# The second lifts of a generated convolution moved from GpSimd to TensorE, and a short feed-forward piece of 20 instead of 24 products

**Profile.** How to read it: one execution, slowest core, us unless ns; L and a number is a source line. 1 busy time by engine, 2 the same in 40 slices (tenths; PEclk the granted TensorE clock), 3 DMA queues, 4 the chain that set the end, 5 groups by cost and what they waited for, 6 DMA issues and landing times.

```text
span 174.8 us, 2467 instructions; the slowest of 8 cores (173.3 to 174.8 us)
## 1 busy us (share of the span) xinstructions
PE 165.1 (94%) x928; PEld 133.9 (77%) x928; DVE 77.1 (44%) x196; ACT 52.2 (30%) x92; POOL 76.5 (44%) x85
## 2 busy tenths in 40 slices
PE   6599989999999999999999999999999999999980
PEld 6498658889788888888888888887788899976520
DVE  7767989156514421304040404324263385483550
ACT  6332295005214314417131313110600000527740
POOL 8487880009933484391625446960020000450053
PEclk9858999999999999999999999999999999999999
DMA  4589937844499975315030000000016437360023
GB/s 103 172 241 292 296 115 192 226 199 119 113 266 333 246 281 181 115 65 180 11 128 0 0 0 0 0 4 0 0 40 195 118 107 179 96 202 33 0 84 156
DMA packets 15243, 22.24 MB, mean 127 GB/s; under 512 B 1824, under 2 KB 10656, under 8 KB 14976
## 3 DMA queue, kind: packets, MB, share of 16 engines
q1 hardware_dynamic: 10912, 12.98, 25.4%
q10 hardware_dynamic: 3680, 7.01, 12.8%
q0 software_dynamic: 640, 2.10, 3.5%
HBM read 15.01 MB, written 3.15 MB: 104 GB/s over the span
## 4 chain that ended last, share of the span: by engine, by line
PE 85%; DVE 6%; DMA 2%; ACT 2%; issue 1%; POOLq 1%; POOL 1%; ACTq 0%; SPq 0%; DVEq 0%
PE bank L925 17%; PE bank L926 17%; PE bank L924 17%; PE bank L851 11%; PE bank L1151 5%; PE bank L657 3%; DMA style<-in_style 2%; PE bank L561 2%; PE bank L1166 2%; PE bank L562 2%; PE bank L1025 1%; ACT z_hi L872 1%; DVE taps L614 1%; PE bank L555 1%; PE bank L1182 1%
## 5 line engine op out<-in xcount | busy, mean ns | idle before, releaser
L920 POOL TENSOR_TENSOR u_lo<-raw,u_hi 128x1024 fp32r<-128x1024 f32 (+1 forms) x11 | 26.5, 2414 | 43.6 <-ACT d_hi L914 30.4
L1309 DVE TENSOR_TENSOR hid<-hid,bank 128x512 f32<-128x512 f32 (+1 forms) x11 | 7.6, 687 | 57.2 <-PE bank L926 57.2
L926 PE MATMUL bank<-z_hi,u_lo 128*128 128x512 f32 (+1 forms) x84 | 32.7, 390 | 0.0
L924 PE MATMUL bank<-z_hi,u_hi 128*128 128x512 f32 (+1 forms) x84 | 32.7, 389 | 0.0
L925 PE MATMUL bank<-z_lo,u_hi 128*128 128x512 f32 (+1 forms) x84 | 32.7, 389 | 0.0
L851 PE MATMUL bank<-taps,xin 128*126 128x128 f32 (+1 forms) x192 | 23.4, 275 | 0.0
L851 PEld LDWEIGHTS bank<-taps,xin 128*126 128x126 f32 (+1 forms) x192 | 22.4, 190 | 0.7 <-issue 0.4
L925 PEld LDWEIGHTS bank<-z_lo,u_hi 128*128 128x128 f32 (+1 forms) x84 | 15.6, 185 | 3.6
L924 PEld LDWEIGHTS bank<-z_hi,u_hi 128*128 128x128 f32 (+1 forms) x84 | 15.6, 185 | 3.5
L926 PEld LDWEIGHTS bank<-z_hi,u_lo 128*128 128x128 f32 (+1 forms) x84 | 15.6, 185 | 3.5
L1232 ACT ACTIVATE hid<-bank 128x512 f32<-128x512 f32 (+1 forms) x11 | 6.6, 598 | 37.9 <-PE bank L926 33.7
(11 more groups left out here) (163 smaller groups left out, 240.2 us busy)
## 6 DMA issues: line engine op xcount, KB each, us to landing
raw<-in_gu ACTq DMA_DIRECT2D x7, 512.0 KB, 5.2
raw<-in_dn ACTq DMA_DIRECT2D x7, 256.0 KB, 5.8
raw<-in_gu SPq DMA_DIRECT2D x3, 512.0 KB, 8.4
taps<-taps SPq DMA_DIRECT2D x8, 192.0 KB, 3.4
taps<-taps SPq DMA_DIRECT2D x4, 288.0 KB, 3.3
xin<-in_xc SPq DMA_DIRECT2D x1, 1024.0 KB, 7.8
res<-in_xr SPq DMA_DIRECT2D x1, 1024.0 KB, 5.4
x_rows<-res SPq DMA_DIRECT2D x4, 256.0 KB, 2.0
```

Source lines behind the costliest of these rows:

```text
L920: last = G.tensor_tensor(low, src, high.bitcast(F32), ALU.subtract)
L924: MM(dst, a_hi, b_hi, start=first, stop=False)
L926: return MM(dst, a_lo, b_hi, start=False, stop=final)
L1309: V.tensor_tensor(hid[0:m, c % 2, :], hid[0:m, c % 2, :], pair(c)[1][0:m, :], ALU.mult).then_inc(S.mul_done, 1)
```

**Timings so far.**

- median of 3 runs: 176.68 us (176.61 to 177.24)
- the profiled execution, its own time: 176.62 us
- its span on the slowest core: 174.8 us
- spans of the 8 cores: 173.3 to 174.8 us
- mean granted TensorE clock of the cores: 0.980 to 1.000
- TensorE products busy: 165.1 us, 94%
- VectorE busy: 77.1 us, 44%
- ScalarE busy: 52.2 us, 30%
- GpSimd busy: 76.5 us, 44%
- share of TensorE in the chain that ended last: 85%

**Task.**

```python
def layer(x, style, w, b, mw, mb, typ):            # 4 layers: same, upsample, same, downsample
    s = style @ mw.T + mb
    weight = SCALE * w * s[:, None, :, None]       # (batch, 32, 32, 3)
    demod = rsqrt(sum(weight * weight, axis=(2, 3)) + EPS)
    weight = weight * demod[:, :, None, None]
    return convolution(x, weight, typ) + b         # with a blur of 4 taps in up and downsample

def ffn0(x, w_gate_up, w_down):                    # 512 -> 2 * 1376 -> 512
    gate_up = einsum('bsh,oh->bso', x, w_gate_up)
    h = silu(gate_up[..., :1376]) * gate_up[..., 1376:]
    return einsum('bsi,hi->bsh', h, w_down)

x = x + ffn0(cond0(x, cond_512), w_gate_up, w_down)     # x: (128, 32, 512)
x = x + ffn1(cond1(x, cond_512), up, down, perm)        # permuted, 16 heads, gelu
```

**Change tried.** The second lifts become products: GpSimd spreads the coefficients over identities (`spread_tables`), TensorE multiplies them by the weights (nine products) and ScalarE copies the results out of PSUM. Of the weights, ScalarE takes the squares, VectorE adds those that the first sums need, and GpSimd adds the rest ahead of `style_sums`. GpSimd also does the Newton step of the demodulation and the products of factors, VectorE keeps the reciprocals. The second half of block 0's last `keep` comes later on VectorE. The style tensor comes in one transfer instead of two, and the constants come later. The idle products become 6, 3, 1 and 1 instead of 6, 3 and 5. The piece of 96 rows becomes piece 6; its gate bank takes 32 of the up rows as well, and the remaining 64 up rows have high and low parts side by side in one operand, so that the second bank takes 8 products instead of 12; VectorE adds the two parts.

```diff
-FCH = [(c, min(P, FF - c)) for c in range(0, FF, P)]
-NF = len(FCH)
+NF = math.ceil(FF / P)
+
+
+SHORT, SHORT_ROWS = 6, FF % P
+REST = P // 2
+FCH = [(P * c, P) for c in range(SHORT)] + [(P * SHORT, SHORT_ROWS)]
+FCH += [(P * c + SHORT_ROWS, P) for c in range(SHORT, NF - 1)]
...
+        def spread_tables(pool, part):
+
+            pool.wait_ge(first_in, 16)
+            eye = early_in[own_rows, EYES:COEF]
+            if part < 2:
+                own = (slice(0, AHEAD), slice(AHEAD, N_REACH))[part]
+                shape = [KT * CH, own.stop - own.start, LAST_Q, CH]
+                ins = G.tensor_tensor(spread[own_rows, own], eye.unsqueeze(1).unsqueeze(1).to_broadcast(shape),
+                                      coef[:, own, :].unsqueeze(3).to_broadcast(shape), ALU.mult)
+            else:
+                shape = [KT * CH, N_LAST, CH]
+                ins = G.tensor_tensor(last_spread[own_rows], eye.unsqueeze(1).to_broadcast(shape),
+                                      last_coef.unsqueeze(2).to_broadcast(shape), ALU.mult)
+            ins.then_inc(spread_ready, 1)
+
+        def second_lifts(pe, part):
+
+            pe.wait_ge(first_in, 16)
+            pe.wait_ge(spread_ready, part + 1)
+            for a in (range(AHEAD), range(AHEAD, N_REACH))[part]:
+                last = MM(lift_products[:, a].rearrange("p l o -> p (l o)"),
+                          spread[own_rows, a].rearrange("p q o -> p (q o)"), w2, start=True, stop=True)
+            if part == 1:
+                last.then_inc(products_ready, 1)
+
+        def last_second_lifts(pe):
+
+            pe.wait_ge(spread_ready, 3)
+            for a in range(N_LAST):
+                last = MM(last_products[KT * CH:P, a].rearrange("p l o -> p (l o)"), last_spread[own_rows, a], w2,
+                          start=True, stop=True)
+            last.then_inc(products_ready, 1)
+
+        def keep_lifts(act, L, which):
+
+            act.wait_ge(products_ready, which + 1)
+            act.wait_ge(lift2_padded, 2 * (L + 1))
+            dst, src = ((lift2a[L][:, slice(*REACH), :], lift_products[:, :, L, :]),
+                        (lift2b[L][:, slice(*LAST_REACH), :], last_products[KT * CH:P, :, L, :]))[which]
+            nc.scalar.activation(dst, src, ACT.Copy).then_inc(sems[L].lift2, 1)
...
-            dve.wait_ge(squares_in, 16)
-            link(V.tensor_tensor(wio, wio, wio, ALU.mult))
-            link(V.tensor_tensor(wio[:, :, 0, :], wio[:, :, 0, :], wio[:, :, 1, :], ALU.add))
-            some, rest = (wio[:, :, k, :].unsqueeze(2).to_broadcast([P, BLOCKS, J, CH]) for k in (0, 2))
-            V.tensor_tensor(wsq[:], some, rest, ALU.add).then_inc(squared, 1)
+            add_first_squares(dve)
...
-        def style_root(act, first):
-            act.wait_ge(summed, 1 if first else 2)
-            src, dst = (first_va, first_dj) if first else (va, dj)
-            nc.scalar.activation(dst[:], src[:], ACT.Sqrt).then_inc(roots, 1)
-
-        def demodulation_sums(dve, b, first):
-            dve.wait_ge(prods, 2 if first else 3)
-            to, x = (first_va[:], b[:, 0:TB]) if first else (va[:], by_layer(b))
-            V.tensor_scalar(to, x, EPS, None, ALU.add).then_inc(summed, 1)
-
-        def demodulation(dve, link, block=None):
-
-            first = block is None
-            dve.wait_ge(roots, 1 if first else 2)
-            own = None if first else slice(block * LAYERS, (block + 1) * LAYERS)
-            v, y = (first_va[:], first_dj[:]) if first else (va[:, own, :], dj[:, own, :])
+        def square_weights(act):
+            act.wait_ge(style_in, 16)
+            own = slice(2 * CH, 3 * CH)
+            nc.scalar.activation(first_squares[own], wio[own, 0], ACT.Square).then_inc(weights_squared, 1)
+            act.wait_ge(weights_squared, 1)
+            nc.scalar.activation(wio, wio, ACT.Square).then_inc(weights_squared, 1)
+
+        def add_first_squares(dve):
+            own = slice(2 * CH, 3 * CH)
+            dve.wait_ge(weights_squared, 1)
+            x = first_squares[own]
+            V.tensor_tensor(x[:, 0, :], x[:, 0, :], x[:, 1, :], ALU.add).then_inc(first_added, 1)
+            dve.wait_ge(first_added, 1)
+            some, rest = (x[:, k, :].unsqueeze(1).to_broadcast([CH, J, CH]) for k in (0, 2))
+            V.tensor_tensor(first_wsq[own], some, rest, ALU.add).then_inc(first_added, 1)
+
+        def add_squares(pool):
+            pool.wait_ge(weights_squared, 2)
+            G.tensor_tensor(wide_sum[:], wio[:, :, 0, :], wio[:, :, 1, :], ALU.add).then_inc(squares_added, 1)
+            pool.wait_ge(squares_added, 1)
+            some, rest = (x.unsqueeze(2).to_broadcast([P, BLOCKS, J, CH]) for x in (wide_sum[:], wio[:, :, 2, :]))
+            G.tensor_tensor(wsq[:], some, rest, ALU.add).then_inc(squares_added, 1)
+
+        def style_root(act, b, first):
+            act.wait_ge(eps_ready, 1)
+            act.wait_ge(prods, 2 if first else 3)
+            src, dst = (b[:, 0:TB], first_dj[:]) if first else (by_layer(b), dj[:])
+            nc.scalar.activation(dst, src, ACT.Sqrt, bias=eps[:, 0:1]).then_inc(roots, 1)
+            to = first_va[:] if first else va[:]
+            nc.scalar.activation(to, src, ACT.Copy, bias=EPS).then_inc(summed, 1)
+
+        def first_demodulation(dve, link):
+
+            dve.wait_ge(roots, 1)
+            v, y = first_va[:], first_dj[:]
             link(V.reciprocal(y, y))
+            dve.wait_ge(summed, 1)
             link(V.scalar_tensor_tensor(v, v, -0.5, y, ALU.mult, ALU.mult))
             link(V.tensor_tensor(v, v, y, ALU.mult))
-            last = V.scalar_tensor_tensor(y, v, 1.5, y, ALU.add, ALU.mult)
-            if first:
-                link(last)
-            else:
-                last.then_inc(demodulated, 1)
+            link(V.scalar_tensor_tensor(y, v, 1.5, y, ALU.add, ALU.mult))
+
+        def layers_of(block):
+            return slice(block * LAYERS, (block + 1) * LAYERS)
+
+        def reciprocals(dve, block):
+            dve.wait_ge(roots, 2)
+            y = dj[:, layers_of(block), :]
+            V.reciprocal(y, y).then_inc(inverse, 1)
+
+        def demodulation(pool, block):
+
+            pool.wait_ge(inverse, block + 1)
+            pool.wait_ge(summed, 2)
+            v, y, t = (x[:, layers_of(block), :] for x in (va, dj, newton))
+            done = 3 * block
+            G.tensor_tensor(t, y, y, ALU.mult).then_inc(refined, 1)
+            pool.wait_ge(refined, done + 1)
+            G.tensor_tensor(t, t, v, ALU.mult).then_inc(refined, 1)
+            pool.wait_ge(refined, done + 2)
+            G.tensor_scalar(t, t, -0.5, 1.5, ALU.mult, ALU.add).then_inc(refined, 1)
+            pool.wait_ge(refined, done + 3)
+            G.tensor_tensor(y, y, t, ALU.mult).then_inc(demodulated, 1)
...
-        def second_factor(dve, link):
+        def second_factor(pool):
+            pool.wait_ge(squared, 1)
...
-        def second_lifts(pool, L, link):
-
-            pool.wait_ge(sems[L].lift_in, 16)
...
                 pe.wait_ge(X.lift2, N_LIFT2)
-                pe.wait_ge(lift2_padded, L + 1)
...
+            if st == 0:
+                dve.wait_ge(second_factors, 1)
+            if st == 1:
+                dve.wait_ge(layer_factors, L + 1)
...
+            down_parts = raw[0:m, c % RAWS, n:n + LEN], down_part[0:m, c % DBUFS, :]
+            if c == SHORT:
+
+                rest = raw[:, c % RAWS, J * P:n].rearrange("p (j m) -> p j m", j=J)
+                at = 0 if up_part is u_hi else REST
+                pairs = u_hi[:, c % UBUFS, J * P:].rearrange("p (j m) -> p j m", j=J)[:, :, at:at + REST]
+                return (raw[:, c % RAWS, 0:J * P], up_part[:, c % UBUFS, 0:J * P]), (rest, pairs), down_parts
+            return (raw[:, c % RAWS, 0:n], up_part[:, c % UBUFS, 0:n]), down_parts
...
-                sp.dma_start(style[:, 0:WIO], d["style"][:, 0:WIO]).then_inc(style_in, 16)
-                sp.dma_start(style[:, WIO:STYLE_COLS], d["style"][:, WIO:STYLE_COLS]).then_inc(squares_in, 16)
-                sp.dma_start(const[:], d["const"]).then_inc(const_in, 16)
+                sp.dma_start(style[:], d["style"]).then_inc(style_in, 16)
+                sp.wait_ge(first_in, 16)
+                sp.dma_start(lifts[0][:, LIFT3A:], d["lifts"][0][:, LIFT3A:]).then_inc(third_in, 16)
                 sp.wait_ge(S.lift_in, 16)
-                sp.wait_ge(third_in, 16)
-                sp.dma_start(lifts[1][:], d["lifts"][1]).then_inc(N.lift_in, 16)
                 for L in range(BLOCKS):
                     sp.dma_start(compact[L][:], d["bd"][L]).then_inc(sems[L].net_in, 16)
+                    if L == 0:
+                        sp.dma_start(lifts[1][:], d["lifts"][1]).then_inc(N.lift_in, 16)
                 sp.dma_start(ends[:], d["ends"]).then_inc(S.ends_in, 16)
                 sp.dma_start(xin[:, :, 0:NBLK], d["xc"]).then_inc(S.x_in[0], 16)
...
+                pool.wait_ge(first_added, 2)
+                for part in range(3):
```

(147 more changed lines are left out.)

73 lines of the change are left out of this document (39 added, 34 removed).

**Outcome.** Change in run time: -1.4%.

The changed kernel took 174.66 us (median of 4 runs, lowest 174.38), the kernel before 176.96 us in the same series. The ratios compare fast runs; one of the four of the changed kernel, at 178.71 us, was slow and is left out. The ratio of the two is 0.9863, with a 95% interval of 0.9827 to 0.9899: faster by 1.4%, about 2.4 us (the two medians differ by 2.3 us). The profiled execution took 174.66 us, and its span was 172.8 us instead of 174.8 us.

What follows compares the result with a forecast made beforehand. The prediction took TensorE as the limit from about 8 us to the network's end. Its terms, 0.9 + 1.0 + 0.8 - 0.3 = 2.4 us, led from 176.7 to 174.3 us, with 172.5 to 176.0 us in 8 of 10 cases.

Steps and rivals of the forecast that it cites:

- the short piece: In the network, the piece of 96 rows: 20 products instead of 24 for gate and up, a gain of 0.9 us.
- the earlier start: Start of the kernel: one idle product there and seeds brought forward put the first step at about 10.3 us, 1.0 us earlier.
- the second seeds: Stretch from 18.1 to 25.5 us: GpSimd has block 1's seeds ready before TensorE asks, saving 0.8 us of waiting.
- the clock: At its lower level from 8 to 14.6 us; with fewer idle products it may return later, a charge of 0.3 us.

**Why the time was forecast well, and the reason half missed.**

The time was forecast at 174.3 us and measured at 174.66 us; by the ratio of 0.9863 it is 2.4 us below the kernel before, the same difference as in the forecast's sum. Of its four terms one held (the short piece), one failed on the cores that matter (the earlier start), one took away a real wait but not the only thing that held its stretch (the second seeds), and one was of the right kind (the clock).

**The main cause.** Two things make the kernel faster: four products fewer in the network (1.0 us), and no more gap on TensorE between block 0's steps and block 1's table products (1.4 us from block 0's first table product to the convolution, of which 0.3 us was lost ahead of it). On the slowest core of both profiles the convolution starts 1.08 us earlier (30.59 instead of 31.67 us), and the network, between the same two places, takes 87.14 instead of 88.17 us; together this is the span's 2.0 us. The timed runs moved by 2.4 us.

**The short piece: held.** It was put at 4 x 0.23 = 0.9 us, with VectorE's extra sums hidden. With the old pieces put back alone the kernel took 175.9 us, a ratio of 0.9929 instead of 0.9863 (1.2 us), and the stretch took 88.16 us again.

**The first step 1.0 us earlier: failed on the slowest core.** The prediction held that idle products keep TensorE from the first step and that GpSimd's spreading and adding would then be the limit, until about 9.5 us. GpSimd was done at 7.85 us on core 0, the slowest. On six of eight cores the first step does come at 8.85 to 9.22 us (9.79 to 11.89 us before). But on cores 0 and 7 it comes at 11.03 us, 0.14 us earlier on core 0. TensorE's own products are the limit there, and the prediction gave the new ones no cost. They are eleven products, six ahead of the first step and five between its halves, and not nine as the description of the change has it. The first six take 2.75 us on core 0 (2.82 us in the timeline, which has 1.55 to 1.74 us on the six early cores), the two idle products 1.06 us and the sums 0.75 us. These two cores are at TensorE's lower level of 1.2 GHz until 13.8 us, though the row of the clock reads 1.00: two passes of 256 columns take 0.85 us, and 0.43 us afterwards. The other five products take another 0.91 us, so core 0 starts the first table product 0.29 us later than before. The metric is the slowest core, and so the start lost 0.3 us instead of gaining 1.0 us.

One gain at the start was not foreseen. In the kernel before the style products begin at 4.25 to 4.96 us on four of eight cores, when their transfer has landed (4.61 us on core 0). In the changed kernel, where the style tensor comes in one transfer and the constants come later, they begin at 3.90 us on all eight. Core 0 began them 0.71 us earlier, and at its first step 0.14 us of that was left. No run put the old transfers back.

The six early cores don't bring the lead home either: five of them wait 0.76 to 2.02 us, and one 0.45 us, for the transfer of the taps ahead of the convolution. The timeline of core 1 of the changed kernel, which ended at 172.0 us:

```profile
29.63 1.59 PE L946 MATMUL bank<-taps,xin 128*128 128x128 f32 x12 [2.02 <-DMA taps<-taps]
```

That wait differs from core to core and run to run: with the old pieces put back, three of the five early cores had none and the other two 0.85 and 0.93 us. What slows the transfer stays open.

**The second seeds, 0.8 us: the wait went, but it was not alone.** From the first table product of block 0 to the first product on the second seeds 6.92 to 6.93 us pass on every core now, and 7.93 to 8.63 us passed before: 1.00 us less on core 0, of which 0.80 us was the wait for GpSimd. From there to block 1's first table product it is 2.63 us now and was 3.12 us, and 0.12 us are lost in the stretch behind. So the stretch from the first table product to the convolution shrank by 1.37 us, where the prediction had 0.8 us. Missed was VectorE. In the kernel before the chain that ended last runs over VectorE here, not over the seeds: its Newton step for block 1 and the factors behind it end at 21.90 us, it begins to take the results at 22.40 us, some 0.8 us after TensorE had ended the last of them, and block 1's table product waits for what it takes last (25.46 us). By my estimate from these rows, seeds 0.8 us earlier alone would have moved nothing at that product. The change freed VectorE as well, in two ways. The Newton step went to GpSimd, which no run took back alone. And block 1's first results are now taken ahead of the second half of block 0's taps. With the old order put back alone the stretch from the second seeds to the table product took 3.20 to 3.21 instead of 2.63 us on all cores, and the kernel 175.27 us (ratio 0.9893, whose interval overlaps with that of 0.9863).

That the seeds are needed early too is shown by the run that made them late with memsets on GpSimd. It took 176.27 us, a ratio of 0.9944, 1.4 us more. On a core that waited 0.88 us for them and 0.30 us for the diagonal table behind them, from the first table product to the convolution 17.23 us passed, as on the slowest core before (17.21 us) and against 15.84 us now, with VectorE's new order in place. So GpSimd and VectorE each hold this stretch when late, and the gain isn't a sum of one part for each. By stretches, core 0 gains 0.14 us at the first step, loses 0.43 us on the way to the first table product, and gains 1.37 us from there: 1.08 us at the convolution, which is what the timeline shows.

**The clock, 0.3 us against: the right kind of cost.** It is charged by what is left out and by waits. Without the two idle products around the style sums the kernel took 174.71 us, the same, since what it brought was lost to the clock: on the slowest core it stood at 0.50 from 10 to 14 us. In the kernel before, 2 instead of 5 idle products gave a ratio of 1.0018: the fewer idle products alone gave nothing. In the run with late seeds four cores fell to 0.50 behind an idle time of 1.90 us and rose again only after 3.4 to 6.8 us, in which TensorE was busy. The Trainium skill, "TensorE: Matmul & The Clock Gate", section "What's actually happening", says that throttled is the default state and that activity releases it. The traces agree in kind: the first twelve passes of idle products take 0.24 us each on every core, and in the kernel before ten such passes take 1.33 us of the timeline on the two cores at the upper level, where they take 2.45 us on the others. But two cores of this kernel stayed throttled until 13.8 us through nearly unbroken activity, and two cores that waited 1.90 us did not fall.

So the total came out as forecast because errors met, which is luck. Start and clock together were put at a gain of 0.7 us and cost 0.3 us on the slowest core, an error of 1.0 us; 0.7 us of it came back, 0.6 us from the stretch around the second seeds (1.37 us instead of 0.8) and 0.1 us from the short piece. The remaining 0.3 to 0.4 us is the difference between the profiled span's 2.0 us and the 2.4 us of the timed runs.

**What to carry to other kernels.**

When the metric is the slowest of several cores, sum the terms on the core with the worst clock at the start, and cost new small products there at the lower level: what is fast on six cores gives nothing if two are still slow. Products left out of a stretch without gaps are the safest term: 0.9 us forecast, 1.0 us found. A wait on the busiest engine can hide an equal one beside it. Before you price the end of a wait, follow the chain that ended last through that stretch, and look in the order of every engine on it for what stands ahead of the released work; here VectorE was as late as the seeds, and its order alone was worth 0.5 us.

**What was not expected of the hardware.**

Two of eight cores ran at the lower level for their first 13.8 us although TensorE was busy nearly all of the time from 1.04 us on, while six had reached the upper level by about 6.5 us (there the first new products take 1.55 to 1.74 instead of 2.82 us). The profile's granted clock doesn't show it: it reads 1.00 in all these windows. At the very start, the first twelve passes of idle products take 2.93 us, 0.24 us each, on all eight cores of both kernels, also at 1.00; where the record shows 0.50, ten such passes take 2.24 us, or 0.22 us each. Here the durations tell the level, and the row doesn't. The Trainium skill, "TensorE: Matmul & The Clock Gate", section "Seeing it yourself", warns that the clock's events in a trace have been unreliable; this case agrees, with a row of 1.00 beside passes of 0.24 us.

A wait can cost more than its length: 1.90 us of idle TensorE was followed by 3.4 to 6.8 us at 1.2 GHz on four cores, and by none on two others (5 and 6) that had waited as long.
